# Layers of unit 6 placed behind the products of the last tile in a DLRM tower

**Profile.** The page is one execution under the profiler, slowest core; times in us unless marked ns, Lnnn a source line. Parts: engine busy times, 40 slices in busy tenths (PEclk is TensorE's granted clock), DMA queues, the critical chain, the costliest instruction groups (busy, mean ns, idle before and its releaser), DMA issues.

```text
span 389.1 us, 9743 instructions
## 1 busy us (share of the span) xinstructions
PE 347.7 (89%) x3976; PEld 316.6 (81%) x3976; DVE 218.1 (56%) x656; ACT 153.3 (39%) x228; POOL 259.3 (67%) x279
## 2 busy tenths in 40 slices
PE   2676759989899999999999999999999999979856
PEld 1675649978799889988998999888998999957856
DVE  1999846663754756555574586285656557312311
ACT  2255425555245453435344534454334533320100
POOL 5777777777777777777777777777777777730000
PEclk9989988999999999999999999999999999989988
DMA  7999873553653565545654464346554763412110
GB/s 180 226 222 225 188 174 90 110 127 94 135 113 84 114 120 119 112 90 110 139 119 86 111 143 116 73 105 128 114 113 91 97 134 86 86 52 39 37 38 1
DMA packets 75921, 44.17 MB, mean 114 GB/s; under 512 B 53298, under 2 KB 69794, under 8 KB 75878
## 3 DMA queue, kind: packets, MB, share of 16 engines
q1 hardware_dynamic: 67174, 25.72, 33.8%
q0 software_dynamic: 8704, 17.84, 18.3%
HBM read 37.78 MB, written 5.76 MB: 112 GB/s over the span
## 4 chain that ended last, share of the span: by engine, by line
PE 67%; DMA 13%; DVE 9%; SPq 7%; issue 3%; ACT 1%; DVEq 0%; ACTq 0%
PE chosen_ps L515 15%; PE chosen_ps L517 13%; PE product L545 12%; PE layer_ps L568 10%; DVE onehot L363 7%; PE layer_ps L574 6%; PE turned L528 6%; DMA gram_dram<-gram 3%; DMA ids_spread<-in_ids_rows 3%; PE layer_ps L562 3%; DMA b<-in_b_top 3%; DMA eT<-in_tbl 3%; SPq L263 2%; SPq L272 2%; PE layer_ps L580 1%
## 5 line engine op out<-in xcount | busy, mean ns | idle before, releaser
L342 POOL DMA_INDIRECT rows<-in_tbl,ids x272 | 258.5, 950 | 84.5 <-issue 75.3
L363 DVE TENSOR_SCALAR onehot<-ids_spread,row_of 128x256 fp32r<-128x256 int32 x576 | 180.1, 383 | 41.0 <-DMA ids_spread<-in_ids_rows 29.6
L515 PE MATMUL chosen_ps<-onehot,table_hi 125*128 125x256 f32 x576 | 157.5, 307 | 25.1 <-DVE onehot L363 24.8
L517 PE MATMUL chosen_ps<-onehot,table_lo 125*128 125x256 f32 x576 | 145.6, 286 | 0.0
L515 PEld LDWEIGHTS chosen_ps<-onehot,table_hi 125*128 125x128 f32 x576 | 112.8, 196 | 31.5 <-issue 16.1
L517 PEld LDWEIGHTS chosen_ps<-onehot,table_lo 125*128 125x128 f32 x576 | 112.5, 195 | 0.3
L471 ACT COPY gram<-product 118x416 f32<-118x416 f32 x58 | 53.4, 921 | 85.3 <-PE product L545 82.3
L442 ACT COPY eT<-turned 128x512 f32<-128x512 f32 (+1 forms) x80 | 52.4, 655 | 62.3 <-PE turned L528 62.3
L545 PE MATMUL product<-eT 128*54 128x52 f32 x2048 | 64.9, 217 | 2.3 <-ACT eT L460 1.3
L545 PEld LDWEIGHTS product<-eT 128*54 128x54 f32 x2048 | 57.0, 131 | 11.9 <-issue 4.2
L452 ACT COPY eT<-chosen_ps 128x256 f32<-128x256 f32 x72 | 46.0, 639 | 42.0 <-PE chosen_ps L517 41.9
(11 more groups left out here) (18 smaller groups left out, 47.2 us busy)
## 6 DMA issues: line engine op xcount, KB each, us to landing
ids_spread<-in_ids_rows SPq DMA_DIRECT2D x72, 128.0 KB
gram_dram<-gram SPq DMA_DIRECT2D x64, 87.8 KB
rows<-in_tbl,ids POOLq DMA_INDIRECT x272
eT<-in_tbl SPq DMA_DIRECT2D x9, 448.0 KB
pairs<-gram_dram SPq DMA_DIRECT2D x32, 58.5 KB
xT<-in_xT SPq DMA_DIRECT2D x8, 128.0 KB, 4.4
pairs<-gram_dram SPq DMA_DIRECT2D x16, 45.5 KB
w1p<-in_W_top SPq DMA_DIRECT2D x1, 702.0 KB
```

What stands on the lines that cost most here:

```text
L342: nc.gpsimd.indirect_dma_start(out=rows[:, at % ROWS_RING, :], out_offset=None, in_=tables[GATHERED[j]], in_offset=bass.IndirectOffsetOnAx ...
L363: made = nc.vector.tensor_scalar(onehot[:, at % PARTS_RING, j, :], ids_spread[:, i % IDS_RING, :], row_of[:, c:c + 1], None, ALU.is_equal)
L515: nc.tensor.matmul(chosen_ps[i % 2][:, 0:UNIT], table_hi[0:CP, k, c, :], hot, start=(c == 0), stop=False)
L517: last = nc.tensor.matmul(chosen_ps[i % 2][:, 0:UNIT], table_lo[0:CP, k, c, :], hot, start=False, stop=(c == CELLS - 1))
```

**Old kernel.**

| What | Value |
|---|---|
| median of 3 runs | 391.6 us |
| the profiled execution | 390.98 us |
| its span in the trace | 389.1 us |
| mean granted TensorE clock | 0.974 |
| TensorE matmuls busy | 347.7 us (89%) |
| VectorE busy | 218.1 us (56%) |
| ScalarE busy | 153.3 us (39%) |
| GpSimd busy | 259.3 us (67%) |

**Reference program.**

```python
e = jnp.stack([tbl_0[ids[:, 0]], ..., tbl_25[ids[:, 25]]], axis=1)
sd = jnp.einsum('bfd,bd->bf', e, dense_features)
ss = jnp.einsum('bfd,bgd->bfg', e, e)
pairs = ss[:, iu, ju]                       # 325 pairs f < g
h = jnp.concatenate([dense_features, sd, pairs, dense_features], axis=1)   # 2048 x 607
h = jnp.maximum(h @ W_top1 + b_top1, 0.0)   # 607 -> 512
h = jnp.maximum(h @ W_top2 + b_top2, 0.0)   # 512 -> 256
y = h @ W_top3                              # 256 -> 1
```

**Modification.** The seven pieces of the layers of unit 6 (tiles 12 and 13) stood in step 15: two behind slot 5, two behind slot 6, three behind slot 7. Now all seven stand behind slot 7 of step 16, which is behind the four batches of products of tile 15. The jobs 7 and 8 follow as before.

```diff
--- before.py
+++ after.py
@@ -82,8 +82,9 @@
 for _u in range(UNITS - 2):
     for _p, _at in enumerate([(3, 4), (3, 6), (4, 0), (4, 2), (4, 4), (4, 6), (5, 0)]):
         PIECE_AT.setdefault((2 * _u + _at[0], _at[1]), []).append((_u, _p))
-for _p, _m in enumerate([5, 5, 6, 6, 7, 7, 7]):
-    PIECE_AT.setdefault((TILES - 1, _m), []).append((UNITS - 2, _p))
+
+for _p in range(PIECES):
+    PIECE_AT.setdefault((TILES, SLOTS - 1), []).append((UNITS - 2, _p))
```

**Outcome.** The edit saved 1.7% of the run time.

The changed kernel takes 385.03 us (median of 4 runs, 384.31 to 386.02), the kernel before 391.62 us (4 runs, 391.15 to 392.38). The ratio is 0.9832, 95% interval 0.9802 to 0.9861: 6.6 us faster. The profiled execution took 386.02 us, the slowest of the four, with a span of 384.2 us.

A forecast was written before the change was run, and what follows sets the result against it. TensorE and the chain from tile 15's products through gram's store and pairs' loads to the last job bound the end in turn. Job done at 381 plus 2.0 us output: span 383 against 389.1; 5.7 of 6 us kept: 385.9 (384.4 to 388.2).

The forecast's parts named there:

- The two terms of the sum: At the last job: 3.4 us of waiting for pairs go, and the job takes 7.5 instead of 10.3 us.
- The stretch ahead of tile 14's job: TensorE behind lot 3 (345.05 us): tile 15's products done near 353 us, then unit 6 in about 13 us, to 366.
- the new gap: Near 347 us, TensorE waits 1 to 2 us for lot 4's row and its copy; 5.7 of 6 us kept for slow clock.
- The feared other end: Gap near 347 us holds clock at 0.5 through products and unit 6: some 12 us more, near 397 us; slower 0.02.
- The slack: Before the last job: tile 15's pairs land near 368 to 369 us, 4 to 5 us before tile 14's job ends.
- the rival account: Unit 6's layers leaving the slow-clock stretch at 345 to 351 us bring the gain; three pieces moved would give 390 to 392 us.

**Why the prediction was right.**

**The mechanism was the forecast one.** I had said that the kernel ends on the chain products of tile 15, store of gram, loads of pairs, last job of layers, that the layers of unit 6 stood ahead of it, and that moving them behind the products takes away the wait for pairs. The time went from 391.6 to 385.0 us (ratio 0.9832, 0.9802 to 0.9861); forecast were 385.9 us and 384.4 to 388.2. The main cause is that tile 15's store and reload start 7.4 us earlier (366.63 to 359.27 us in the traces), so that they are over before TensorE needs the pairs. The 3.4 us in which TensorE waited for pairs are gone. The main cause is shown by undoing it alone: with TensorE's order left as changed and only tile 15's store held back, until TensorE had done the first piece of tile 14's job, the kernel took 391.62 us (1.0021 of the kernel before, which took 390.8 us beside it; 0.9997 to 1.0044), waited 3.5 us for pairs, and ran the layer behind at half clock.

**The two terms of the sum.** Forecast were 3.4 us of waiting and 2.8 us of half clock in the last job. In the traces the waiting stretch is 3.5 us shorter, and the last job, from its first matmul on pairs to the last copy, 3.0 us (10.26 to 7.22), at a granted clock of 1.00 instead of 0.50. That the clock is a consequence of the wait, and not of the loads, is shown too: with the store still held back but idle matmuls of 3.6 us filling the wait, the clock stayed at 1.00, and the kernel took 0.9954 of the time before (388.44 us on its chip) against 1.0021 without them. The Trainium skill's page "TensorE: Matmul & The Clock Gate", section "HAM oscillation — how this bites in real kernels", describes just this: a wait for a DMA leaves the next stretch of matmuls cold; this case's traces agree, with 0.50 behind 3.4 and 3.5 us of idling and 1.00 where the wait was filled.

**The stretch ahead of tile 14's job was forecast as nearly neutral, and that it came out even in the two traces is in part luck.** From lot 3's transposes to the start of tile 14's job TensorE takes 20.55 us in both. Before, unit 6's layers began there, waited 0.22 us for their own pairs, and met a clock of 0.5 (the first six matmuls on pairs took 2.48 us, later ones 1.46). After, the half clock falls on tile 14's last products (1.74 instead of 1.01 us) and there is a wait of 0.48 us for the last lot's copy, while unit 6's layers run at 1.00 throughout. I had put this stretch at 20.95 us and kept another 0.3 us back for a slow clock behind the new gap; in this trace neither was spent. But in the four further traces in which TensorE had the changed order up to this point (those with tile 15's store held back, with and without idle matmuls) the stretch took 19.2 us once, at clock 1.00 throughout, and 21.7 to 22.0 us three times, with the clock at 0.50 up to 351 us or beyond. So this term varies by more than I kept back for it. The feared other end, half clock through all of unit 6, did not come in any of them: unit 6's first layer ran at 1.00 each time. The measured gain is 6.6 us where 5.7 were forecast; the interval of the ratio is 5.4 to 7.8 us, so the 0.9 us between them is not clear of noise.

**The slack.** I had tile 14's store at 348 us, tile 15's, behind it in the queue, at 358, and the pairs landing at 368 to 369 us, 4 to 5 us ahead of need. The stores came at 349.8 and 359.3 us, the last load ended at about 369, and the need was at 374.3; the slack took up what the stores were late. Holding the store back until unit 6's first layer was done (issued at 362.2 us) cost nothing that can be told: 385.57 us. And with only the last three of the seven pieces moved, the store came at 365.3 us, the pairs just in time, and the kernel took 385.53 us (0.9845, 0.9816 to 0.9873). So the rival account, that the gain lies in taking the layers out of the stretch with slow clock, is wrong: in that run the first layer was left there, and its first two pieces ran at a granted clock of 0.50.

**What to carry to other kernels.**

Ahead of the last long store and reload, do only the work that feeds it; keep independent work for the time in which it is under way. How much to move is a threshold: enough that TensorE is still busy when the data lands, and beyond that nothing more could be measured (moving three of the seven pieces gave 0.9845, all seven 0.9832, within each other's intervals; fewer than three was not tried). The same advice stands in the Trainium skill, "DMA: Bandwidth & Descriptors", section "Rules for kernel authors" (issue the DMA early, compute, wait late); here it was worth 1.7%. Price a wait on TensorE by its length and by the half clock behind it: here 3.4 us of waiting cost 6.4 by the two traces.

**What the runs showed of the hardware.**

- The half clock behind a wait lasted differently long in runs of nearly the same wait: the last job took 10.26 us behind 3.37 us of idling in the kernel before and 9.43 us behind 3.51 us with the store held back, against 7.22 us at full clock. A price for it read from one trace is good to about 1 us.
- The length of one wait did not by itself tell the clock behind it. At lot 3's transposes TensorE had waited 1.62 us for rows in the changed kernel's trace, and the clock was 0.50 behind; in the run with tile 15's store held back and 15 idle matmuls in the wait it had waited 1.84 us at the same place, and the clock stayed at 1.00. What made the difference, the chip or the work ahead, was not tested.
- An fp32 matmul of 128 columns written once in the kernel is two entries of TensorE in the trace (x64 for 32), 115 ns each at full clock (7.39 us by 64), while a transpose of fp32 rows is one (272 for 272 in the profile). Filler must be sized by entries.
- Idle matmuls of 3.6 us, read by nobody, held the granted clock at 1.00 through a wait and gave back 2.6 us by the ratios (roughly 1 to 4). With the transfer started early enough they are not needed.
